# A transformer feed-forward kernel on one Trainium2 core: four output buffers instead of three, and a new order on every engine

**Profiler page.** How to read it: one execution, slowest core, us unless ns; L and a number is a source line. 1 busy time by engine, 2 the same in 40 slices (tenths; PEclk the granted TensorE clock), 3 DMA queues, 4 the chain that set the end, 5 groups by cost and what they waited for, 6 DMA issues and landing times.

```text
span 76.2 us, 1335 instructions
## 1 busy us (share of the span) xinstructions
PE 65.2 (86%) x362; PEld 46.0 (60%) x362; DVE 57.9 (76%) x159; ACT 57.6 (76%) x117; POOL 49.7 (65%) x70
## 2 busy tenths in 40 slices
PE   2989799999999999999999999999976878767500
PEld 1337699988988988788686686678423322322300
DVE  4033940899996969687784798999699999897970
ACT  4205657995998899999999899987899999953000
POOL 4000993050466059984999979668979999999600
PEclk9999999999999999999999999999999999999995
DMA  0499999999990202465003633463301270331934
GB/s 0 117 331 396 402 390 313 217 286 377 386 358 26 49 20 55 92 175 100 9 0 76 130 70 69 140 140 69 69 0 25 44 206 0 146 138 57 351 147 138
DMA packets 14199, 11.65 MB, mean 153 GB/s; under 512 B 9504, under 2 KB 9768, under 8 KB 14192
## 3 DMA queue, kind: packets, MB, share of 16 engines
q1 hardware_dynamic: 13920, 11.30, 48.9%
q0 software_dynamic: 128, 0.26, 1.8%
q10 hardware_dynamic: 144, 0.00, 0.1%
HBM read 7.36 MB, written 2.10 MB: 124 GB/s over the span
## 4 chain that ended last, share of the span: by engine, by line
PE 47%; POOL 14%; DMA 10%; issue 8%; ACT 8%; DVE 6%; POOLq 2%; DVEq 1%; SPq 0%; ACTq 0%
PE bank_y L1082 26%; POOL o_sb L406 7%; PE bank_z L1094 7%; DMA x_sb<-in_x 6%; PE bank_t L1076 4%; DMA out<-o_sb 4%; PE bank_z L1096 3%; POOL o_sb L413 3%; POOL pre L396 2%; ACT unread L560 2%; POOLq L72 2%; ACT q_mg L590 2%; POOL x_sb L374 2%; DVE amax L849 1%; DVE z1s L902 1%
## 5 line engine op out<-in xcount | busy, mean ns | idle before, releaser
L1082 PE MATMUL bank_y<-WT_hi,xT_hi 128*128 128x512 f32 x32 | 14.1, 442 | 0.0
L1082 PE MATMUL bank_y<-WT_hi,xT_lo 128*128 128x512 f32 x32 | 12.6, 394 | 0.0
L1082 PE MATMUL bank_y<-WT_lo,xT_hi 128*128 128x512 f32 x32 | 12.5, 391 | 0.0
L1198 PE MATMUL bank_z<-wqT,qT 128*128 128x512 bf16 x40 | 10.1, 380 | 1.4 <-ACT qT L599 0.8
L374 POOL TENSOR_TENSOR x_sb<-x_sb,b_b 128x512 f32<-128x512 f32 x8 | 10.1, 1274 | 0.0
L1094 PE MATMUL bank_z<-RT_w,xT_hi 128*128 128x272 f32 x32 | 9.1, 332 | 0.3 <-DVE RT_w L732 0.3
L505 ACT CAST xT_hi<-bank_t 128x512 fp32r<-128x512 f32 x8 | 4.7, 588 | 5.2 <-PE bank_t L1076 5.2
L396 POOL TENSOR_TENSOR pre<-z1s,b_b 128x512 f32<-128x512 f32 x4 | 6.6, 1640 | 1.6 <-DVE z1s L902 1.6
L367 POOL DMA_DIRECT2D B_sb<-in_L_cond_B x4 | 3.7, 931 | 5.8 <-DMA x_sb<-in_x 5.8
L1096 PE MATMUL bank_z<-RT_w,xT_lo 128*128 128x136 f32 x32 | 7.3, 227 | 0.0
L732 DVE TENSOR_TENSOR xT_lo<-bank_t,xT_hi 128x512 fp32r<-128x512 f32 x8 | 5.3, 682 | 2.3 <-ACT xT_hi L505 2.3
(11 more groups left out here) (116 smaller groups left out, 176.9 us busy)
## 6 DMA issues: line engine op xcount, KB each, us to landing
x_sb<-in_x SPq DMA_DIRECT2D x8, 256.0 KB, 5.4
wq_sb<-in_L_ffn_w SPq DMA_DIRECT2D x8, 256.0 KB, 10.2
out<-o_sb SPq DMA_DIRECT2D x7, 256.0 KB, 2.0
W_sb<-in_L_cond_W SPq DMA_DIRECT2D x4, 256.0 KB, 5.5
b_b<-in_L_ffn_b SPq DMA_DIRECT2D x2, 256.0 KB, 11.4
w_row<-w_steps SPq DMA_DIRECT2D x2, 256.0 KB, 3.7
A_sb<-in_L_cond_A SPq DMA_DIRECT2D x1, 256.0 KB, 4.6
B_sb<-in_L_cond_B POOLq DMA_DIRECT2D x4, 64.0 KB, 6.9
```

The source lines that it names most:

```text
L1082: last = nc.tensor.matmul(dst, lhsT=left[a], rhs=right[b], start=start and k == 0, stop=stop and k == 2)
L1198: last = nc.tensor.matmul(bank_of(n, t)[:], lhsT=qT[n][:, t % 2, c, :], rhs=wqT[n][:, c, :], start=c == 0, stop=c == C - 1)
```

**Starting point.**

| what | value |
|---|---|
| median of 3 runs | 78.23 us (78.17 to 78.6) |
| the profiled execution: time, span | 78.0 us, 76.2 us |
| mean granted TensorE clock | 0.988 |
| TensorE (PE) busy | 65.2 us, 86% of the span |
| VectorE (DVE) busy | 57.9 us, 76% |
| ScalarE (ACT) busy | 57.6 us, 76% |
| GpSimd (POOL) busy | 49.7 us, 65% |

**Task.**

```python
def cond(x, language_ids, W, Wr, A, B):              # 8 experts, rank 16, top 2
    base = einsum('btd,od->bto', x, W)
    logits = einsum('btd,ed->bte', x, Wr) + one_hot(language_ids) * 5.0
    topw, topi = top_k(logits, 2)
    gates = sum(one_hot(topi, E) * softmax(topw)[..., None], axis=-2)
    h = einsum('btd,erd->bter', x, A)
    return base + 2.0 * einsum('bter,bte,eor->bto', h, gates, B)

def fake_quant(x):
    s = maximum(max(abs(x), axis=-1, keepdims=True) / 127, 1e-8)
    return clip(round(x / s), -127, 127) * s

def ffn(y, gamma, beta, w1, b1, w3, b3):
    h = layernorm(y, eps=1e-5) * gamma + beta
    h = einsum('bti,oi->bto', fake_quant(h), fake_quant(w1)) + b1
    h = gelu(h)
    return einsum('bti,oi->bto', fake_quant(h), fake_quant(w3)) + b3

x = x + ffn(cond(x, ...), ...)
```

**Modification.**

`OUT_BUFS` goes from 3 to 4, which gives `z2s` and `o_sb` a fourth slot and shifts which store every later output waits for. Besides, the lists of SyncE, GpSimd, ScalarE, VectorE and TensorE get another order. No call is added or removed, and no function's body changes. The core of the diff (SyncE, GpSimd, ScalarE, VectorE, TensorE in this order; what is left out are further exchanges of neighbours in the same lists):

```diff
 
 TAIL1 = 4
 TAIL2 = 4
-OUT_BUFS = 3
+OUT_BUFS = 4
 EARLY = 4
 HEATING = 8
 BY_DMA = ((1, 2, 3, 4), (0, 1, 2, 3))
@@ -326,23 +326,23 @@
             store_steps(0)
             turn_weight(0, 1)
             turn_weight(0, 2)
+            turn_weight(0, 3)
             load_row(0)
-            turn_weight(0, 3)
-            turn_weight(1, 0)
             turn_q(0, 1)
-            turn_weight(1, 1)
-            turn_weight(1, 2)
             turn_q(0, 2)
             store_steps(1)
+            turn_weight(1, 0)
             turn_q(0, 3)
+            turn_weight(1, 1)
+            turn_q(1, 0)
+            turn_weight(1, 2)
+            turn_q(0, 4)
             load_row(1)
             turn_weight(1, 3)
-            turn_q(0, 4)
-            turn_q(1, 0)
             turn_q(1, 1)
             turn_q(1, 2)
+            turn_q(1, 3)
             store(0)
-            turn_q(1, 3)
             store(1)
             store(2)
             store(3)
...
@@ -449,36 +449,36 @@
             bias_logits(0)
             gate_h(0)
             router_sum(4)
-            add_b3(0)
             rstd_of(0)
+            router_sum(5)
             add_beta(0)
-            router_sum(5)
             rstd_of(1)
             router_sum(6)
             router_sum(7)
             bias_logits(1)
             add_beta(1)
             rstd_of(2)
+            add_b3(0)
             add_beta(2)
+            gate_h(1)
             rstd_of(3)
-            gate_h(1)
             add_beta(3)
             add_b1(0)
             add_b3(1)
+            add_b1(1)
+            rstd_of(4)
+            add_b1(2)
+            rstd_of(5)
             add_b3(2)
-            rstd_of(4)
-            add_b1(1)
-            rstd_of(5)
-            add_b1(2)
+            add_b1(3)
             rstd_of(6)
-            add_b1(3)
             add_b3(3)
             add_b3(4)
             rstd_of(7)
             times_row(0)
-            add_x(0)
             add_b3(5)
             times_row(1)
+            add_x(0)
             add_x(1)
             times_row(2)
             add_x(2)
...
@@ -624,94 +624,94 @@
             high_router()
...
             high_x(7)
-            high_h(0)
+            router_part(5)
             round_weight(0, 0)
+            variance(0)
+            router_part(6)
+            round_weight(0, 1)
+            round_weight(0, 2)
+            variance(1)
             narrow_weight(0, 0)
-            router_part(5)
-            variance(0)
-            round_weight(0, 1)
             narrow_weight(0, 1)
-            round_weight(0, 2)
+            narrow_weight(0, 2)
+            router_part(7)
+            round_weight(0, 3)
             copy_steps(0)
-            narrow_weight(0, 2)
-            variance(1)
-            round_weight(0, 3)
-            router_part(6)
-            router_part(7)
+            round_weight(1, 0)
+            variance(2)
             round_q(0, 0)
             narrow_weight(0, 3)
-            variance(2)
-            round_weight(1, 0)
+            round_weight(1, 1)
+            exponential(1)
             narrow_weight(1, 0)
-            round_weight(1, 1)
             round_q(0, 1)
+            copy_steps(1)
+            variance(3)
+            narrow_weight(1, 1)
+            narrow_q(0, 1)
             integers(0, 0)
-            exponential(1)
-            variance(3)
-            round_weight(1, 2)
-            copy_steps(1)
-            gelu_table()
-            narrow_q(0, 1)
-            narrow_weight(1, 1)
             round_q(0, 2)
             high_h(1)
-            narrow_weight(1, 2)
+            narrow_q(0, 2)
+            gelu_table()
+            round_weight(1, 2)
+            round_q(0, 3)
             gelu(0)
-            narrow_q(0, 2)
+            narrow_q(0, 3)
             variance(4)
             round_weight(1, 3)
-            round_q(0, 3)
-            narrow_q(0, 3)
-            narrow_weight(1, 3)
-            variance(5)
             round_q(1, 0)
             gelu(1)
+            narrow_q(1, 0)
+            variance(5)
+            narrow_weight(1, 2)
+            narrow_weight(1, 3)
             round_q(0, 4)
-            narrow_q(1, 0)
+            gelu(2)
             narrow_q(0, 4)
+            round_q(1, 1)
             variance(6)
-            round_q(1, 1)
-            gelu(2)
+            gelu(3)
             narrow_q(1, 1)
+            round_q(1, 2)
             round_q(0, 5)
-            gelu(3)
+            narrow_q(1, 2)
             variance(7)
             integers(0, 5)
-            round_q(1, 2)
+            round_q(1, 3)
+            scale_token(0)
             round_q(0, 6)
-            scale_token(0)
-            narrow_q(1, 2)
+            narrow_q(1, 3)
             gelu(4)
-            round_q(1, 3)
             integers(0, 6)
             scale_token(1)
             round_q(0, 7)
-            narrow_q(1, 3)
             gelu(5)
             integers(0, 7)
             round_q(1, 4)
             scale_token(2)
-            round_q(1, 5)
             gelu(6)
             integers(1, 4)
+            round_q(1, 5)
+            scale_token(3)
             gelu(7)
-            scale_token(3)
             integers(1, 5)
             round_q(1, 6)
             integers(1, 6)
...
@@ -967,84 +967,84 @@
             weight_steps(1)
...
-            choose(1)
             gate(1)
-            scale_y(3)
             largest(0, 2)
             step_of(0, 2)
+            inverse_of(0, 2)
+            scale_y(3)
             rescale(0, 0)
-            inverse_of(0, 2)
             low_h(1)
             largest(0, 3)
             step_of(0, 3)
+            inverse_of(0, 3)
+            rescale(0, 1)
             largest(1, 0)
-            inverse_of(0, 3)
+            step_of(1, 0)
+            inverse_of(1, 0)
             scale_y(4)
-            rescale(0, 1)
+            rescale(0, 2)
             normalise(4)
-            step_of(1, 0)
             largest(0, 4)
-            inverse_of(1, 0)
+            largest(1, 1)
+            step_of(0, 4)
+            step_of(1, 1)
+            inverse_of(0, 4)
+            rescale(0, 3)
             scale_y(5)
-            step_of(0, 4)
-            inverse_of(0, 4)
-            rescale(0, 2)
+            inverse_of(1, 1)
             normalise(5)
-            largest(1, 1)
-            step_of(1, 1)
+            largest(1, 2)
+            step_of(1, 2)
             largest(0, 5)
-            inverse_of(1, 1)
+            step_of(0, 5)
+            inverse_of(1, 2)
+            largest(1, 3)
+            inverse_of(0, 5)
             scale_y(6)
-            step_of(0, 5)
-            rescale(0, 3)
-            inverse_of(0, 5)
+            step_of(1, 3)
             normalise(6)
-            largest(1, 2)
+            inverse_of(1, 3)
             largest(0, 6)
-            step_of(1, 2)
-            largest(1, 3)
-            inverse_of(1, 2)
+            scale_y(7)
             step_of(0, 6)
-            scale_y(7)
+            rescale(0, 4)
             inverse_of(0, 6)
-            step_of(1, 3)
-            rescale(0, 4)
-            inverse_of(1, 3)
+            normalise(7)
             add_b1(4)
-            normalise(7)
             largest(0, 7)
-            largest(1, 4)
+            rescale(0, 5)
             step_of(0, 7)
             inverse_of(0, 7)
...
@@ -1221,72 +1221,70 @@
...
             transpose_W(2)
-            router(3, range(1, 2))
-            transpose_x(5)
-            router(3, range(2, 4))
+            router(3, range(3, 4))
+            base(0, range(1, 2))
+            router(4)
             transpose_W(3)
-            base(0, range(0, 1))
-            router(4, range(0, 1))
-            base(1, range(0, 1))
-            router(4, range(1, 2))
-            base(1, range(1, 2))
-            router(4, range(2, 3))
-            base(0, range(1, 2))
+            base(1, range(0, 2))
             router(5, range(0, 1))
             transpose_x(6)
-            router(4, range(3, 4))
             transpose_B()
+            base(0, range(2, 3))
+            router(5, range(1, 2))
             base(1, range(2, 3))
-            router(5, range(1, 2))
+            router(5, range(2, 3))
+            transpose_h(0)
+            router(5, range(3, 4))
+            router(6, range(0, 1))
             transpose_x(7)
+            base(0, range(3, 4))
+            router(6, range(1, 2))
+            lora(0)
+            router(6, range(2, 4))
+            router(7, range(0, 1))
             base(1, range(3, 4))
-            transpose_h(0)
...
             base(2)
             lora(2)
+            base(3, range(0, 3))
             transpose_q(0, 0)
             turn_steps(1)
-            base(3)
+            base(3, range(3, 4))
             lora(3)
-            base(4, range(0, 2))
+            base(4, range(0, 3))
+            transpose_h(1)
             product(0, 0)
-            base(4, range(2, 4))
-            transpose_h(1)
-            base(5, range(0, 3))
+            base(5, range(0, 2))
```

(156 more changed lines are left out.)

**Effect.** The edit cost 2.7% of the run time.

| what | before | after |
|---|---|---|
| median of 10 runs each | 78.2 us (77.71 to 78.64) | 80.7 us (79.83 to 81.43) |
| ratio | | 1.0273, 95% interval 1.0224 to 1.0322 |
| the profiled execution: time, span | 78.0 us, 76.2 us | 80.72 us, 78.9 us |
| mean granted TensorE clock | 0.988 | 0.970 |
| busy: TensorE, VectorE | 65.2, 57.9 us | 66.6, 61.1 us |

The account below looks back on a forecast made before the run. The prediction took TensorE to bound the kernel up to about 53.6 us, then the last tile's chain through VectorE and ScalarE. It summed 78.23 - 0.46 - 0.5 to about 77.3 us, range 76.3 to 78.5.

Parts of the forecast that it names:

- the fourth buffer: Before add_x(5) at 69.91 us: 0.46 us idle read as waiting for store 2; four buffers need store 1, saving 0.46 us.
- the chain of the last tile: After 53.6 us: GpSimd's bias additions earlier for rstd, 1.35 us of ScalarE work no longer ahead of round_q(0,7); 0.5 us gained.
- Reordering gives nothing while TensorE is gapless: Up to about 53.6 us: TensorE works gaplessly at clock 1.00 and keeps all matrix work, so no gain there.
- The slower case that was named: Second-layer work ahead of variance(t) on ScalarE delays bank release; three TensorE stalls of 0.6 us, 79.1 us; slower: chance 0.23.

**Why the prediction was wrong.**

The prediction said 77.3 us (76.3 to 78.5), faster by 0.46 us for the fourth buffer and 0.5 us for a shorter chain of the last tile; the kernel took 80.7 us against 78.2 (ratio 1.0273, 1.0224 to 1.0322). The step that failed is the chain of the last tile: the sum took the lengths of VectorE's operations from the old trace as fixed, and the new order made three of them longer, by 2.5 us in all.

**The main cause, which the prediction didn't have.** VectorE's normalise (the last step of a tile's layer norm), with two tensor inputs in SBUF, and GpSimd's operations of 128x512 elements don't run side by side here: the one that starts later waits for the other. In the old order normalise started 0.1 to 0.2 us earlier each time, and GpSimd paid, 0.5 us apiece, at places where that cost little. In the new order GpSimd starts first, and normalise of tiles 5, 6 and 7 took 1.74, 1.35 and 1.62 us instead of 0.74 (stretched, in the text below), on an engine that was busy 7.93 of 8 us from 56 to 64 us. The Trainium skill, page "SBUF — State Buffer", section "SBUF: two separate sides", calls the pair of ports that VectorE and GpSimd share an exclusive lock, which goes for the whole instruction to whichever starts first, and names VectorE operations with two SBUF inputs among those that need it; the traces agree, with 1.74 against 0.75 us.

Shown by runs: with one input of normalise read from PSUM for these tiles the new kernel took 77.16 us instead of 80.7, for tile 5 alone 77.44 us, while the same edit for the three tiles gave the old kernel 0.6 us (77.31 beside 77.95). None of these 18 executions of the new order took more than 78.93 us, and none of the ten of the unedited new kernel less than 79.83. The traces of the new order and its edits go the same way: 80.72 and 81.08 us with three and two stretched operations, 76.93 to 78.03 us with none. One of these, of 78.03 us, had normalise with its old operands, and only one addition of the tail (add_x(4)) back in its old place. What the traces of the two kernels with the PSUM operand don't show is a lost meeting that the operand made good at tile 5, since normalise(5) came 0.22 us ahead of GpSimd's addition in both.

**"Reordering gives nothing while TensorE is gapless": the wrong question.** The prediction took TensorE as the bound of the first 53.6 us, where a new order could gain nothing. TensorE did get gaps between 37 and 44 us (0.52 us for the gates, 0.27 us for scale_y, and 0.35 us where a DMA transpose landed in 4.0 us instead of 2.4), and its last matmul of lora(7) came 0.96 us later. By the trace, the gap for the gates stands behind a meeting, too: a VectorE addition of 128x32 elements that they need, both inputs in SBUF, took 1.08 us where it began behind a GpSimd operation, and 0.16 us in the old order. But the first two gaps, 0.47 and 0.27 us there, are also in the kernel with normalise fed from PSUM, which took 77.16 us, and in the execution of 78.03 us that last matmul came at 54.45 us, not earlier than the 54.33 us of the new kernel. They are not the cause. The third gap made tile 3's product and normalise(5) late, by enough to lose to GpSimd by 0.11 us; that this lateness turned the order is read from traces, and no run isolates it. In the five traces of the new order and its edits three transposes landed in 4.0 or 4.1 us, and in each case a 16 KB transfer of the instruction queue began 1.9 to 2.1 us after the transpose was issued (at 41.62 us in the new kernel). In the two kernels with the PSUM operand it began 0.2 or 0.3 us ahead of the issue of one (at 39.26 and 39.67 us), and none took 4 us there. Whether this tips the meeting from one execution to the next is open.

**The fourth buffer: a gain of about the forecast size, by luck.** The prediction put the 0.46 us of idle time before add_x(5) down to the store of tile 2. That store had landed at 68.71 us, before the rescale ahead of add_x(5) ended at 69.44, and the same 0.46 us stands there in every kernel traced, with three buffers and with four; what it is stays open. The old kernel with four buffers alone took 77.6 us beside 77.95 (0.9955, 0.9918 to 0.9993). By its trace 0.25 us of that come from two later outputs, add_x(6) and the first half of the last, which no longer wait for the stores of tiles 3 and 4.

**The last tile: right about GpSimd, wrong about what comes behind it.** GpSimd's bias additions did move ahead of the last variance, as forecast, and rstd of the last tile came 0.2 us earlier than before, although its variance came 1.0 us later. But VectorE, behind by its stretched operations, finished normalise(7) 1.76 us later than before: an operation's length depended on what GpSimd was doing. The 0.5 us themselves are not seen either. With normalise fed from PSUM, so without stretched operations, the new order needs 5.09 us from the read-out of the last variance to the start of the tile's rounding round_q(0,7), and the old order 5.06. The prediction counted 1.35 us of ScalarE's work as no longer ahead of that rounding, but narrow_q(1,3), 0.61 us, came in its place.

**The slower case that was named.** It gave 79.1 us, by second-layer work on ScalarE delaying the variances, the release of the banks and so TensorE's base products. The traces don't show that: TensorE was busy for 7.96 of 8 us from 48 to 56 us, and the one wait of a base product that its trace names, 0.27 us, is for VectorE's scale_y.

**What followed from the cause, and what stays open.** The late last tile left TensorE waiting for 1.5 us, and its clock then fell to 0.50, half of 2.4 GHz, from 71 to 74 us; a product of four matmuls took 1.91 us there instead of 1.02. Executions of the new kernel with a mean clock of 0.992 and 0.994 took 79.91 and 79.83 us, so of the 2.5 us the clock accounts for about 0.8 at most. In the new order the last step and rounding also stand behind a store (add_x(4) waits 0.33 us for it and takes 0.69); with that call put back the executions ran from 78.03 to 81.02 us, which doesn't settle its share. The new order with three buffers was not run.

**What to carry to other kernels.**

A duration read from a trace holds only beside what ran with it: when orders change on VectorE and GpSimd, list the VectorE operations with both inputs in SBUF, and the rounding of the last tile, which reads one tensor from SBUF and was stretched as well, and look which GpSimd operation each will meet, and who starts first. Where the two engines work side by side, leaving one input of the VectorE operation in PSUM takes the meeting away (about 3 us here for an edit of two operands and two waits). An order that depends on one engine coming first by 0.1 us is not robust: with one wait added to settle one such meeting, the next ones were lost and the time was as long as before (81.22 us).

**What the runs showed of the hardware that was not expected.**

A VectorE operation that loses such a meeting shows no idle time; it is simply longer, and ends 0.54 or 0.55 us after GpSimd's operation does, less than the 0.74 us that it takes alone. A GpSimd operation that loses ends about 1.15 us after VectorE's (48.89 against 50.04 us and 52.38 against 53.53 us in the kernel before). A tenth of a microsecond decides: with the end of the first of two GpSimd additions put at its start plus 1.27 us, normalise slipped in between them when it started 0.21 or 0.17 us ahead of that end, and waited for both when it started 0.07 us ahead. VectorE operations of 128x512 elements with one input in PSUM took 0.67 to 0.76 us in all eight traces, also where they began behind a GpSimd operation (0.68 us at 68.10 us in the kernel before, 0.13 us behind one of 1.33 us). The rounding of the last tile, with its one tensor input in SBUF, is not among them: it took 0.48 us where it began 0.10 us ahead of the next GpSimd operation (with the PSUM operand for tile 5 alone), and 0.92 us where it began in the middle of one (kernel before).
